# The mask's second orientation turned on TensorE instead of loaded, with the graph layer's row shift in two halves

## The diff under test

The second orientation is no longer loaded. TensorE makes it late in the kernel by matmuls of `see_t` against the identity: for the first three quarters of the keys into the two score buffers in PSUM (`flip`, one for each tile of 128 rows, two in flight), for the last quarter into a work bank that ScalarE copies to SBUF (`flip_last`, four). `peaks` has two parts now, 768 and 256 keys wide (before 512, 256 and 256), and reads the wide part's mask from PSUM. `see` on VectorE and the second diagonal on GpSimd are gone. ScalarE makes `see_t` of chunks 0, 2, 4, 6 and GpSimd of 1, 3, 5, 7 (before 0, 2, 4 and the rest). `row_shift`, and what follows from it, goes by halves of the rows. All four programs have a new order.

```diff
-PEAKS = ((0, 2), (2, 3), (3, 4))
+PEAKS = ((0, 3), (3, 4))
-UNUSED = 4
+UNUSED = 2
+SEE_T_BY = "spspspsp"
...
+        see = score[:, :, :, :].rearrange("p g h n -> p g (h n)")
...
-            for c in range(CHUNKS):
-
-                sp.wait_ge(cap_step, c + 1)
-                sp.wait_ge(see_t_pool if see_t_on_pool(c) else see_t_made, see_t_count(c))
-                sp.dma_start(adj_raw[:, c, :], adj_n[c]).then_inc(adj_n_loaded[c], 16)
...
-                elif name == "see":
-
-                    dve.wait_ge(adj_n_loaded[k], 16)
-                    nc.vector.tensor_scalar(see[:, k, :], adj_raw[:, k, :], 0.0, IN_SIGHT, ALU.is_le, ALU.mult
-                                            ).then_inc(see_made, 1)
...
+                    if part == 0:
+                        for q in range(first, end):
+                            wait_read(dve, "to_row", q)
+                        dve.wait_ge(flipped, k + 1)
+                        last = nc.vector.tensor_tensor_reduce(
+                            out=unused[t % UNUSED][:, 0:width], in0=to_row[:, 0:width], in1=see[:, t % 2, 0:width], scale=1.0,
+                            scalar=-3e38, op0=ALU.subtract, op1=ALU.max, accum_out=peak[:, part, t:t + 1])
...
-                    dve.wait_ge(peaks_done, len(PEAKS) * CHUNKS)
+                    dve.wait_ge(peaks_done, (len(PEAKS) - 1) * CHUNKS + (k + 1) * TILES)
...
+                elif name == "flip":
+
+                    if k < 2:
+                        pe.wait_ge(see_t_ready, CHUNKS)
+                        pe.wait_ge(clipped, GROUPS - 1 + k)
+                    else:
+                        pe.wait_ge(peaks_done, k - 1)
+                    for c in range(CHUNKS - PAIR):
+                        last = nc.tensor.matmul(see[:, k % 2, c * P:(c + 1) * P], see_t[:, c, k * P:(k + 1) * P], eye_b[:, :],
+                                                start=True, stop=True)
+                    last.then_inc(flipped, 1)
+                elif name == "flip_last":
+                    pe.wait_ge(see_t_ready, CHUNKS)
+                    for n in range(PAIR * PAIR):
+                        t, c = k * PAIR + n // PAIR, CHUNKS - PAIR + n % PAIR
+                        last = nc.tensor.matmul(bank(name, k)[:, n * P:(n + 1) * P], see_t[:, c, t * P:(t + 1) * P],
+                                                eye_b[:, :], start=True, stop=True)
+                    last.then_inc(done_of(name, k), 1)
```

VectorE's program from the last quarter's statistics on, before and after:

```diff
-... stats_y clip*2 x1 gather peaks*2 stats_z peaks gather
-peaks*3 res norm_z peaks stats_y peaks x1 stats_z peaks*3 norm_z peaks*13 row_shift leaky*2 hide ...
+... stats_y clip gather clip*2 x1 gather stats_z gather norm_z res stats_y x1
+stats_z peaks*2 norm_z peaks*12 row_shift peaks*2 row_shift leaky*4 hide ...
```

More of the change, by code:

```diff
@@ L70, in hidden_by_tensor @@
     return c % 2 == 1
-def see_t_on_pool(c):
-    return c not in (0, 2, 4)
 def see_t_count(c):
-    return sum(see_t_on_pool(n) == see_t_on_pool(c) for n in range(c + 1))
+    return SEE_T_BY[:c + 1].count(SEE_T_BY[c])
 def hidden_by_pool(n):
@@ L97 @@
     "tensor": """
[L98 to L102, removed]
@@ L103 @@
-        project scores attend to_row scores attend to_row wh attend*2 wh warm*5 project turn_z warm*4 to_row wh warm*9
-        turn_z warm*1 to_row warm*13 wh warm*1 base_row near_row base_row warm*2 near_row share*20
+        warm*14 turn_x key warm*2 query turn_x spread_key warm*2 spread_key spread_query value spread_query query key
+        scores*2 turn_x spread_key value spread_key key attend*2 scores spread_key scores spread_key*2 query spread_key
+        value scores attend scores attend scores attend*2 weights scores attend scores*2 bias_row attend scores*2
@@ new lines @@
+        attend*2 scores*2 project attend scores attend scores attend scores*2 attend*2 scores attend scores*2 attend
+        scores attend scores attend*2 scores project scores attend scores attend scores attend*2 scores attend turn_z
+        attend*2 scores project attend scores*2 attend turn_z scores to_row attend to_row attend*2 wh warm*1 wh
+        flip_last project turn_z flip_last flip*2 to_row flip_last warm*3 flip wh flip*2 turn_z warm*1 flip_last flip
+        warm*2 flip warm*2 flip warm*4 to_row warm*11 wh warm*2 base_row warm*1 near_row warm*4 base_row near_row
@@ L105 @@
+        warm*16 share*20
         """,
     "scalar": """
[L107 to L110, removed]
@@ L111 @@
-        turn_z inverse log inverse exp*2 to_row exp log rstd_y inverse to_row wh log inverse wh rstd_z turn_z rstd_y
-        to_row rstd_z wh turn_z wh base_row gat_exp*5 base_row gat_exp*5 below gat_exp below gat_exp*5 below*2
+        rstd_x turn_x rstd_x key turn_x query rstd_x spread_key spread_query value see_t key query exp turn_x
+        spread_key exp value key log inverse exp spread_key see_t spread_key exp query exp value exp log inverse exp
+        log weights exp*2 inverse exp log inverse exp*2 log inverse exp*2 see_t exp log rstd_y exp inverse exp*2 log
@@ L113 @@
+        inverse exp log exp*2 inverse exp log exp rstd_z log inverse*2 exp*3 log inverse rstd_y exp log inverse exp
+        turn_z log see_t exp rstd_z inverse log inverse exp turn_z exp to_row exp log rstd_y to_row inverse log inverse
+        wh rstd_z wh flip_last turn_z rstd_y to_row flip_last rstd_z wh flip_last turn_z flip_last wh base_row
+        gat_exp*3 base_row gat_exp*9 below gat_exp*4 below*3
         """,
     "vector": """
-        stats_x norm_x stats_x*2 norm_x cap key query cap spread_key spread_query query key clip*2 spread_key cap*2 key
@@ L116 @@
[L116 to L120, removed]
@@ L121 @@
-        leaky*5 hide leaky*3 hide gat_inverse leaky gat_inverse leaky above leaky hide above out gat_inverse out above
-        gat_inverse with_x1 out above with_x1 out
+        stats_x norm_x stats_x cap norm_x key stats_x query cap spread_key spread_query key query cap*3 clip*2
+        spread_key key gather clip spread_key cap spread_key query clip*2 cap clip cap gather clip*3 gather clip gather
+        bias_row clip plus_bias clip*2 res gather clip stats_y clip x1 clip gather clip*2 gather clip stats_z clip*2
@@ L123 @@
+        gather plus_bias clip*2 gather plus_bias res gather clip*2 norm_z stats_y clip x1 gather clip gather clip
+        stats_z clip res gather norm_z stats_y clip gather clip*2 x1 gather stats_z gather norm_z res stats_y x1
+        stats_z peaks*2 norm_z peaks*12 row_shift peaks*2 row_shift leaky*4 hide leaky hide leaky*7 hide leaky*2 hide
+        gat_inverse*2 leaky*2 hide above out gat_inverse above*2 with_x1 gat_inverse out*2 above with_x1 out
         """,
     "pool": """
-        norm_x see_t diagonal_t plus_beta see_t diagonal_t*2 see_t add*2 diagonal add diagonal see_t plus_beta add
@@ L126 @@
-        diagonal_t*2 add diagonal_t*2 diagonal*2 see_t add diagonal add*2 diagonal add diagonal plus_beta diagonal
-        add*2 diagonal_t hide*11 with_x1*2
+        norm_x add plus_beta*2 see_t add*2 see_t diagonal_t*2 add see_t diagonal_t plus_beta add*5 diagonal_t see_t
+        diagonal_t*3 add diagonal_t add hide*11 with_x1*2
         """,
@@ L140, in numbers @@
     if name == "see_t":
-        return [c for c in range(CHUNKS) if see_t_on_pool(c) == pool]
+        return [c for c in range(CHUNKS) if SEE_T_BY[c] == engine[0]]
     if name == "add":
@@ L180, in take_turns @@
                 take(("sums", k // PAIR), 0)
-        elif (name, k) == ("to_row", QUARTERS - 1):
+        elif (name, k) in (("to_row", QUARTERS - 1), ("near_row", 1)):
             take((name, k), 1)
-        elif name in ("project", "turn_z", "to_row", "wh"):
+        elif name == "flip_last" or (name, k) == ("near_row", 0):
+            take((name, k), 2)
+        elif name in ("project", "turn_z", "to_row", "wh", "base_row"):
             take((name, k), BANKS - 1)
-        elif name not in ("scores", "share", "warm"):
+        elif name not in ("scores", "share", "warm", "flip"):
             take((name, k), round_all % BANKS)
@@ L191, with build @@
 TURN = take_turns()
-def build(nc, x, adj_t, adj_n, weights, out):
+def build(nc, x, adj_t, weights, out):
     with ExitStack() as ctx:
@@ L206, in build @@
         see_t = sb("see_t", [P, CHUNKS, N], BF16)
-        see = sb("see", [P, CHUNKS, N], BF16)
+        see_last = sb("see_last", [P, CHUNKS, QUARTER], BF16)
         adj_raw = sb("adj_raw", [P, CHUNKS, N], I32)
@@ L236, in build @@
         gat_below = inverse[:, :, :].rearrange("p a n -> p (a n)").rearrange("p (q t f) -> p q t f", q=QUARTERS, f=D)
-        unused = [gat_above[:, :, :, :].rearrange("p q t f -> p (q t f)").bitcast(BF16)[:, n * HALF:(n + 1) * HALF]
+        unused = [gat_above[:, :, :, :].rearrange("p q t f -> p (q t f)").bitcast(BF16)[:, n * N:(n + 1) * N]
                   for n in range(UNUSED)]
@@ L269, in build @@
         adj_t_loaded = [sem(f"adj_t_loaded{c}") for c in range(CHUNKS)]
-        adj_n_loaded = [sem(f"adj_n_loaded{c}") for c in range(CHUNKS)]
```

(68 more changed lines are left out.)

## The computation

```python
h = relu(layernorm(x))
# layer 0: q, k, v = h @ W.T + b; heads of 32
s = where(adj == 0, -10, clip(q @ k.T / sqrt(32), -10, 10))   # per chunk of 128 keys
x = x + layernorm(sum_over_chunks(softmax(s) @ v) @ Wo.T + bo + h) * gamma + beta
# layer 1
h = relu(layernorm(x))
Wh = h @ W;  s_i = Wh @ a1;  s_j = Wh @ a2
e = where((adj > 0) | eye, leaky_relu(s_i[:, None] + s_j[None, :], 0.2), -inf)
x = x + elu(softmax(e) @ Wh)
```

## Where the time went without the edit

| what | value |
|---|---|
| time, median of 3 runs (lowest to highest) | 142.1 us (140.06 to 142.2) |
| profiled execution: its time | 142.17 us |
| its span, slowest core (all 8: 136.1 to 140.4) | 140.4 us |
| TensorE matmul busy | 117.8 us (84%) |
| VectorE busy | 113.0 us (80%) |
| ScalarE busy | 87.9 us (63%) |
| GpSimd busy | 69.1 us (49%) |
| read from HBM by that core | 9.51 MB |

### Its profile

The page is one execution under the profiler, slowest core; times in us unless marked ns, Lnnn a source line. Parts: engine busy times, 40 slices in busy tenths (PEclk is TensorE's granted clock), DMA queues, the critical chain, the costliest instruction groups (busy, mean ns, idle before and its releaser), DMA issues. The chain is left out here.

```text
span 140.4 us, 2662 instructions; the slowest of 8 cores (136.1 to 140.4 us)
## 1 busy us (share of the span) xinstructions
PE 117.8 (84%) x940; PEld 82.7 (59%) x940; DVE 113.0 (80%) x258; ACT 87.9 (63%) x153; POOL 69.1 (49%) x66
## 2 busy tenths in 40 slices
PE   6957989999955999799979999979587964987860
PEld 6936866765523465364544555736576964977860
DVE  6475579957429767999999999799999949899763
ACT  3153587999961469987975797876033024867950
POOL 4009700099937490098992449707000007999700
PEclk9996899999995599999999999999999999999996
DMA  4899997029996003820031000000000000000022
GB/s 103 138 342 325 309 317 132 0 60 125 140 334 245 1 5 19 345 84 2 5 90 60 0 5 0 0 0 7 0 0 2 0 0 5 0 0 0 0 77 75
DMA packets 4621, 11.77 MB, mean 84 GB/s; under 512 B 512, under 2 KB 1792, under 8 KB 4608
## 3 DMA queue, kind: packets, MB, share of 16 engines
q1 hardware_dynamic: 4464, 11.47, 30.0%
q10 hardware_dynamic: 144, 0.13, 0.5%
HBM read 9.51 MB, written 0.52 MB: 71 GB/s over the span
## 5 line engine op out<-in xcount | busy, mean ns | idle before, releaser
L876 PE MATMUL score<-query_stack,key_stack 128*128 128x256 f32 x128 | 27.3, 336 | 4.2 <-DVE probs L657 4.1
L876 PEld LDWEIGHTS score<-query_stack,key_stack 128*128 128x128 f32 x128 | 20.5, 199 | 12.5 <-DVE probs L657 6.1
L459 POOL TENSOR_TENSOR gathered<-gathered,scaled 128x512 f32<-128x512 f32 x11 | 17.1, 1557 | 21.5 <-DVE scaled L675 21.5
L480 POOL TENSOR_TENSOR adj_raw<-adj_raw,see_t 128x512 f32<-128x512 f32 x11 | 14.0, 1306 | 19.3 <-DVE adj_raw L759 19.3
L657 DVE SCALAR_TENSOR_TENSOR probs<-score,cap 128x1024 f32<-128x1024 f32 x16 | 19.5, 1219 | 4.0 <-ACT score L535 3.9
L535 ACT ACTIVATE score<-score,bound 128x1024 f32<-128x1024 f32 x16 | 17.4, 1087 | 8.5 <-PE score L876 8.3
L902 PE MATMUL work<-probs,value 128*32 128x256 f32 x256 | 20.1, 392 | 0.0
L955 PE MATMUL score<-wh,adj_raw 128*128 128x130 f32 x128 | 16.1, 281 | 3.6 <-ACT adj_raw L568 3.6
L442 POOL TENSOR_SCALAR see_t<-adj_raw 128x1024 bf16<-128x1024 int32 x5 | 18.9, 3771 | 0.0
L532 ACT ACTIVATE probs<-score 128x1024 f32<-128x1024 f32 x16 | 16.3, 1020 | 3.4 <-PE score L882 3.3
L955 PEld LDWEIGHTS score<-wh,adj_raw 128*128 128x128 f32 x128 | 14.9, 190 | 4.8 <-ACT adj_raw L568 2.6
(11 more groups left out here) (111 smaller groups left out, 185.3 us busy)
## 6 DMA issues: line engine op xcount, KB each, us to landing
adj_raw<-adj_t SPq DMA_DIRECT2D x8, 512.0 KB, 12.8
adj_raw<-adj_n SPq DMA_DIRECT2D x8, 512.0 KB, 7.5
query_stack<-query_parts SPq DMA_DIRECT2D x4, 256.0 KB, 6.6
query_stack<-query_parts SPq DMA_DIRECT2D x4, 128.0 KB, 5.5
out<-gat_above SPq DMA_DIRECT2D x4, 128.0 KB, 1.9
w_in<-weights SPq DMA_DIRECT2D x1, 449.0 KB, 9.7
x_in<-x SPq DMA_DIRECT2D x1, 384.0 KB, 6.5
w_in<-weights ACTq DMA_DIRECT2D x1, 129.5 KB, 3.2
```

Source lines behind the costliest of these rows:

```text
L459: nc.gpsimd.tensor_tensor(gathered[:, q % 2], gathered[:, q % 2], scaled[:, k % 2], ALU.add).then_inc(added, 1)
L480: nc.gpsimd.tensor_tensor(ring[:, k, :], ring[:, k, :], see_t[:, k % CHUNKS, side(k // CHUNKS)], ALU.subtract).then_inc(hidden_pool, 1)
L876: last = nc.tensor.matmul(score[:, k % 2, h, :], key_stack[:, h, c * P:(c + 1) * P], query_stack[:, h, of_quarter(q)], start=h % 2 == 0 or ...
```

## A guess before measuring

VectorE was taken to set the pace around the change, TensorE close behind. From 142.1 us before, about -7 us in the score stage and about -0.5 us in the tail gave 134.5 us, range 131 to 139.

## On the chip

New time over old: 0.9468, so faster.

| | before | after |
|---|---|---|
| time, median of 4 executions each | 141.42 us | 133.38 us |
| ratio, undisturbed executions (95% interval) | | 0.9468 (0.9358 to 0.9578) |
| profiled execution: time, span of the slowest core | 142.17, 140.4 us | 132.87, 131.1 us |
| spans of the 8 cores, profiled execution | 136.1 to 140.4 us | 130.1 to 131.1 us |
| VectorE busy, TensorE busy | 113.0, 117.8 us | 109.2, 119.6 us |

The medians take in every execution, and the ratio leaves out those in which one die was slowed, so the gain is 8.0 us by the medians and 5.3%, or 7.5 us of 141, by the ratio. The cores also lie closer together: 1.0 us from fastest to slowest instead of 4.3 us.

A forecast was written before the change was run, and what follows sets the result against it.

The forecast's parts named there:

- The hole: Score stage, about 36.6 us: VectorE's wait for the second mask and TensorE's for VectorE's clip go, 3 to 4.6 us.
- The clock: TensorE, 40 to 60 us: if idling caused the 0.83 granted clock, up to 3.4 us return; 1.5 us counted.
- VectorE's 5.9 us of conversions: Score stage: eight `see` leave VectorE, but TensorE has under 1 us in 20 to spare; 2 us counted.
- The tail: Behind the last clip: peaks move there, wide ones save time, the split row shift hides about 1 us; about -0.5 us.
- The 8.2 us of the sum: Tail: peak time following the last `norm_z`, against 6.1 us for thirteen narrow peaks; 2 us lost, about repaid by the shorter chain.
- The other side: PSUM mask reads at twice the estimate (7 us more), flips delaying last to_row and wh, score stage giving only the hole: about 143 us.

## Review

### Why the prediction was right

The forecast was 134.5 us with a range of 131 to 139 us; 133.38 us was measured. The main cause of the gain, 7.5 us by the ratio of 0.9468 and 8.0 us by the medians, is that a hole in the score stage went away. VectorE, which sends its steps in order, reached the first conversion of the second mask 4.6 us before the load had landed; on the slowest core TensorE ran out of work at 40.6 us, shortly before the landing at 41.2 us, and stood until 43.7 us, when VectorE had done the steps that stood ahead of the clip it needed. With that conversion moved three clips later, and the GpSimd step that hangs on it one addition later, the kernel before took 136.1 us (ratio 0.9651, 0.9583 to 0.9720): 4.9 of the 7.5 us. With a similar wait put into the kernel after, it took 141.37 us, as slow as before.

- **The hole lies on the path and goes (3 to 4.6 us).** Right. TensorE was busy 16.05 of 20 us there before and 19.75 after.
- **The clock gives back up to 3.4 us, counted as 1.5 us.** Right in kind. The granted clock fell to 0.50, which is 1.2 GHz, after TensorE had stood still, and was 0.50 in the windows behind, with TensorE busy again. Keeping TensorE busy in the put-back hole held the clock at 1.00, which is 2.4 GHz, and took 1.6 us off by the ratio, 2.0 us by the median of the eight spans (136.35 instead of 138.35 us). The Trainium skill, "TensorE: Matmul & The Clock Gate", section "What's actually happening", says that "the default state is throttled, and activity releases the throttle"; the trace agrees, 0.50 behind the idle spell and 1.00 with matmuls in its place. Hole and clock together were summed as about 5 us, and moving the step gave 4.9 us; how these divide in the original hole was not measured.
- **VectorE's 5.9 us of conversions can't all be collected; 2 us counted.** Right in kind, undersized. Eight such conversions put back into the kernel after cost 2.9 us (ratio 0.9671 beside 0.9468). Without them TensorE sets the pace, busy 20.00 of 20 us from 60 to 80 us, and VectorE has 1.6 us free there; what fits into such free time costs nothing.
- **The tail gives 0.5 us.** This term missed, by less than a microsecond: from the last clip to the first `leaky` it takes 23.2 us instead of 22.9 us on the same core. The steps up to the last `norm_z` did become 2.2 us shorter (12.7 us instead of 14.9), as counted. But from there to the last peak it takes 9.8 us instead of 5.4, 4.4 us more where 2 us were counted. The 8.2 us of the sum are the twelve peaks ahead of the first half of the row shift; two more peaks and that half's small steps follow, 1.6 us. The wide peak was taken as 0.89 us and is 0.95 us, 0.5 us over eight. From the last peak to the first `leaky` it is 0.7 us instead of 2.6. Of this the split itself is worth 0.75 us by the median core, where 1 us was counted: with the row shift in one piece that core took 131.35 instead of 130.6 us, and the ratio, 0.9458 beside 0.9468, shows no difference.
- **The other side: slow reads of the mask from PSUM and flips that hold up the rows.** Didn't come. The six matmuls of a flip take 0.5 us from the first start to the last end, and the trace lists no idle time of VectorE ahead of the wide peaks and 0.3 us ahead of the first narrow one. Its price of 143 us does not come out of its terms either: 142.1 us less the hole (3 to 4.6 us) plus 7 us is 144.5 to 146 us.

```profile
L712 DVE CUSTOM_DVE_ANT_0 gat_above<-x_in,score x8: 946/949/954, 93.2 to 100.0; 128x768 bf16<-128x768 f32 x8
...
L719 DVE CUSTOM_DVE_ANT_0 gat_above<-work,see_last,peak x8: 476/480/485, 101.2 to 104.8; 128x256 bf16<-128x256 f32 x8
```

That the number came so close is in part luck: the conversions gave about a microsecond more than counted and the tail about a microsecond less, and the two misses cancel.

The terms don't simply add across kernels: the put-back hole was deeper than the old one (TensorE idle 5.2 us at once, 3.1 us before), so its 8.0 us can't be read as the old hole's price; the 4.9 us of the moved step can. What remains, 7.5 - 4.9 = 2.6 us, with some 1.8 us either way by the intervals, fits the 2.9 us of the conversions put back alone. Whether the rest of the change is worth anything (the new order of the steps, the loads that are gone, one `see_t` moved from GpSimd to ScalarE, GpSimd's second diagonal) was not tried by itself. The cores also lie closer together, 1.0 us from fastest to slowest instead of 4.3 us; the median core gained 138.0 - 130.6 = 7.4 us in the profiled executions.

### What to carry to other kernels

Look for a step that waits for a load inside an engine's fixed order while other work stands ready behind it: here one wait of 4.6 us, in 140, left four engines idle for 2.8 to 4.6 us each, and moving the step took 4.9 us back. Price a hole as its standstill plus what TensorE's clock takes afterwards, read from the granted clock in the windows behind it: of the 8.0 us of the put-back hole about 2 us were the clock. Work taken off an engine that is nearly tied with another was worth what the other let through, here half.

### What the runs showed of the hardware

- A matmul of the 128x128 float32 warm tile shows as two records in the trace (72 for 36 in the program), 0.115 us apart at a granted clock of 1.00: 0.23 us for each matmul. A filler sized by one record's time came out twice too long, and the kernel with it took 143.27 us instead of 141.37.
- In the put-back hole TensorE's granted clock was 0.50 in the windows from 42 to 48 us, though TensorE was busy again from 43.4 us on: from 44 to 46 us it sent 10 matmuls, and 24 in the same window where it had been kept busy through the hole. So part of the price of a stall shows in the windows behind it, with the engine busy throughout.
